# Four rounded pair blocks, a fold by accumulating DMA, and the group's sum on GpSimd

### What is the reference?

```python
def cin(e, filters):                     # e: [1024, 32 fields, 32 width]
    x0 = prev = e
    for W in filters:                    # two layers of 128 maps
        z = einsum('bhd,bmd->bhmd', x0, prev).reshape(b, h * m, d)
        prev = relu(einsum('bpd,pn->bnd', z, W[0]))
        outs.append(prev)
    return concatenate(outs, axis=1).sum(-1)
h = concatenate([cin(e, (filter_0, filter_1)), dense_ctx], axis=1)
h = relu(h @ W_top1 + b_top1)
h = relu(h @ W_top2 + b_top2)
y = h @ W_top3
```

### What was edited?

All four full blocks now go as rounded parts (`ROUNDED = 0`), and their first matmuls are placed after step 4. ScalarE fills its slots in the order of `REGIONS`; the chain of VectorE lies on the slot at `UPPER`. Of the widest fold a DMA adds 896 of 1024 elements per tile in place, as soon as ScalarE has filled a duo; GpSimd adds the remaining 128 with the chain, and folds the rest one duo later, after the next duo's transfer has been issued. After the first duo of a group GpSimd waits for the next group's rests before it folds. ReLU and sum of the four tiles of a group move from VectorE to GpSimd. `filter0_sum` and `twice`, used only at the start, share memory with `total`. The last duo is folded without DMA.

```diff
+REGIONS = (2, 3, 1, 0)
+UPPER = 1024
+FOLDED_FOR = {0: 1, 2: 2, 3: 4}
+POOLINGS = 3
-ROUNDED = 2
-FULL_AFTER, HIGH_AFTER, RESTS_AFTER, LAST_CONTRACT_AFTER = 4, 5, 5, 6
+ROUNDED = 0
+FULL_AFTER, HIGH_AFTER, RESTS_AFTER, LAST_CONTRACT_AFTER = 4, 4, 5, 6
...
-            def fold_duo(bt, g, duo):
...
-                for n, width in enumerate((1024, 512, 256)):
+            def add_by_transfer(n):
+                tiles = scaled[:, n % DUOS, :, :]
+                pool.wait_ge(fill_scaled, (n + 1) * (2 * S_FILLS))
+                pool.dma_start(tiles[:, :, MAPS:UPPER], tiles[:, :, UPPER + MAPS:2 * UPPER],
+                               accum_op=ALU.add).then_inc(transferred[n % DUOS], 16)
+
+            def add_chain(n, width=MAPS):
+                tiles = scaled[:, n % DUOS, :, :]
+                pool.wait_ge(fill_scaled, (n + 1) * (2 * S_FILLS))
+                pool.wait_ge(chain_added, (n + 1) * V_ADDS)
+                nc.gpsimd.tensor_tensor(tiles[:, :, 0:width], tiles[:, :, 0:width], tiles[:, :, UPPER:UPPER + width],
+                                        ALU.add).then_inc(folded, 1)
+
+            def fold_levels(n):
+                G, duo = n // DUOS, n % DUOS
                 tiles = scaled[:, duo, :, :]
+                if n < GROUPS * DUOS - 1:
+                    pool.wait_ge(transferred[duo], (G + 1) * 16)
+                for k, width in enumerate((COLS, 256)):
+                    pool.wait_ge(folded, n * FOLDS + 1 + k)
                     nc.gpsimd.tensor_tensor(tiles[:, :, 0:width], tiles[:, :, 0:width], tiles[:, :, width:2 * width],
                                             ALU.add).then_inc(folded, 1)
...
+            def pool_group(G):
+                tile = total[:, G % 2, :]
...
+                nc.gpsimd.tensor_scalar(out=tile, in0=tile, scalar1=0.0, scalar2=None, op0=ALU.max).then_inc(total_added, 1)
+                nc.gpsimd.tensor_tensor(tile[:, 0:HALF], tile[:, 0:HALF], tile[:, HALF:COLS], ALU.add).then_inc(total_added, 1)
+                nc.gpsimd.tensor_tensor(tile[:, 0:MAPS], tile[:, 0:MAPS], tile[:, MAPS:HALF], ALU.add).then_inc(total_added, 1)
+                nc.gpsimd.tensor_tensor(acc, tile[:, 0:MAPS], acc, ALU.add).then_inc(pooled1_added, 1)
...
-            for n in range(GROUPS * DUOS):
-                fold_duo(n // (GROUPS_OF_BT * DUOS), n // DUOS % GROUPS_OF_BT, n % DUOS)
+            for n in range(GROUPS * DUOS - 1):
+                add_by_transfer(n)
                 first = FIELDS + AHEAD + n * GATHERS
+                if n % DUOS == 0:
+                    for bt, f in rows[first:first + GATHERS]:
+                        gather(bt, f)
+                    if n < (GROUPS - 1) * DUOS:
+                        pool.wait_ge(rests_ready, n // DUOS + 2)
+                    if n:
+                        fold_levels(n - 1)
+                    add_chain(n)
+                    if n:
+                        pool_group(n // DUOS - 1)
+                else:
+                    fold_levels(n - 1)
...
+                    add_chain(n)
+            fold_levels(GROUPS * DUOS - 2)
+            fold_pooled(BATCH_TILES - 1)
+            add_chain(GROUPS * DUOS - 1, UPPER)
+            fold_levels(GROUPS * DUOS - 1)
+            pool_group(GROUPS - 1)
...
-                    if i == 0 and positive(G * DUOS + (duo - 1)):
-                        act.wait_ge(folded, (G * DUOS + (duo - 1)) * FOLDS)
+                    if i == 0 and positive(G):
+                        act.wait_ge(transferred[duo], G * 16)
+                    if i in FOLDED_FOR and positive(G):
+                        act.wait_ge(folded, G * (DUOS * FOLDS) + (FOLDED_FOR[i] + (duo - DUOS) * FOLDS))
...
-                            at = (i * UNIT_H + c) * MAPS
+                            at = (REGIONS[i] * UNIT_H + c) * MAPS
...
-            def pool_total(G, par, j):
-            def pool_group(G):
...
-                        acc = scaled[:, duo, a, 0:MAPS]
+                        acc = scaled[:, duo, a, UPPER:UPPER + MAPS]
...
-                        if positive(G) and step == POOL_TOTAL_DURING and n % 2:
-                            pool_total(G - 1, 1 - par, n // 2)
-                    if positive(G) and step == POOL_TOTAL_DURING:
-                        pool_group(G - 1)
```

More of the change, by code:

```diff
@@ L64 @@
 EARLY_AFTER, TURN_AFTER, TURNED_AFTER = 0, 1, 2
-FIELDS_AFTER, MAPS_AFTER, SPLIT_AFTER, POOL_MAPS_AFTER, POOL_TOTAL_DURING = 4, 6, 6, 7, 5
+FIELDS_AFTER, MAPS_AFTER, SPLIT_AFTER, POOL_MAPS_AFTER = 4, 6, 6, 7
 HALF_TURN_AFTER, HALF_COPY_AFTER = 1, 2
@@ L107, in dlrm_tower @@
         identity = sb("identity", [P, P])
-        filter0_sum = sb("filter0_sum", [P, BLOCKS, MAPS])
         filter1_full = sb("filter1_full", [P, FIELDS * MAPS])
@@ L122, in dlrm_tower @@
         early_t = sb("early_t", [P, P])
-        twice = sb("twice", [P, TILES, 2 * FIELDS])
         repeated = sb("repeated", [P, 2, COLS])
@@ L144, in dlrm_tower @@
         total = sb("total", [P, 2, COLS])
+        no_total = total[:, :, :].rearrange("p a c -> p (a c)")
+        filter0_sum = no_total[:, 0:BLOCKS * MAPS].rearrange("p (t n) -> p t n", t=BLOCKS)
+        twice = no_total[:, BLOCKS * MAPS:BLOCKS * MAPS + TILES * 2 * FIELDS].rearrange("p (j f) -> p j f", j=TILES)
         pooled0_wide = sb("pooled0_wide", [P, BATCH_TILES * COLS])
@@ L174, in dlrm_tower @@
         spread = pb("spread")
-        repeated_half, group_sum = spread[:, 0:HALF], spread[:, HALF:HALF + MAPS]
+        repeated_half = spread[:, 0:HALF]
         turned_fields = maps_sum[:, 0:P]
@@ L224, in dlrm_tower @@
         folded = sem("folded")
+        transferred = [sem(f"transferred{duo}") for duo in range(DUOS)]
         pooled_folded = sem("pooled_folded")
@@ L378, in gather @@
                                         ).then_inc(rows_gathered, 16)
-            def fold_duo(bt, g, duo):
-                G = bt * GROUPS_OF_BT + g
-                before = (G * DUOS + duo) * FOLDS
-                tiles = scaled[:, duo, :, :]
-                pool.wait_ge(fill_scaled, (G * DUOS + duo + 1) * (2 * S_FILLS))
-                pool.wait_ge(chain_added, (G * DUOS + duo + 1) * V_ADDS)
-                for n, width in enumerate((1024, 512, 256)):
-                    if n:
-                        pool.wait_ge(folded, before + n)
+            def add_by_transfer(n):
[3 more added lines that the diff above has]
+                               accum_op=ALU.add).then_inc(transferred[n % DUOS], 16)
@@ L390, in fold_duo @@
                     nc.gpsimd.tensor_tensor(tiles[:, :, 0:width], tiles[:, :, 0:width], tiles[:, :, width:2 * width],
                                             ALU.add).then_inc(folded, 1)
-                pool.wait_ge(folded, before + 3)
+                pool.wait_ge(folded, n * FOLDS + 3)
                 if positive(G - 1):
-                    pool.wait_ge(total_added, (G - 1) * TILES)
-                here = total[:, g % 2, duo * 2 * MAPS:(duo + 1) * 2 * MAPS].rearrange("p (j n) -> p j n", j=2)
+                    pool.wait_ge(pooled1_added, G)
@@ L396, in fold_duo @@
+                here = total[:, G % 2, duo * 2 * MAPS:(duo + 1) * 2 * MAPS].rearrange("p (j n) -> p j n", j=2)
                 nc.gpsimd.tensor_tensor(here, tiles[:, :, 0:MAPS], tiles[:, :, MAPS:2 * MAPS],
                                         ALU.add).then_inc(folded, 1)
+            def pool_group(G):
+                tile = total[:, G % 2, :]
+                steps = G * POOLINGS
+                pool.wait_ge(folded, (G + 1) * (DUOS * FOLDS))
+                nc.gpsimd.tensor_scalar(out=tile, in0=tile, scalar1=0.0, scalar2=None, op0=ALU.max).then_inc(total_added, 1)
+                pool.wait_ge(total_added, steps + 1)
+                nc.gpsimd.tensor_tensor(tile[:, 0:HALF], tile[:, 0:HALF], tile[:, HALF:COLS], ALU.add).then_inc(total_added, 1)
+                pool.wait_ge(total_added, steps + 2)
+                nc.gpsimd.tensor_tensor(tile[:, 0:MAPS], tile[:, 0:MAPS], tile[:, MAPS:HALF], ALU.add).then_inc(total_added, 1)
+                pool.wait_ge(total_added, steps + POOLINGS)
+                pool.wait_ge(pooled1_added, G + 1)
+                acc = pooled1[:, G // GROUPS_OF_BT * MAPS:(G // GROUPS_OF_BT + 1) * MAPS]
+                nc.gpsimd.tensor_tensor(acc, tile[:, 0:MAPS], acc, ALU.add).then_inc(pooled1_added, 1)
@@ L414, in _ @@
                     nc.gpsimd.memset(early_t[0:1, 0:1], 0.0).then_inc(dense_wanted, 1)
-            for n in range(GROUPS * DUOS):
-                fold_duo(n // (GROUPS_OF_BT * DUOS), n // DUOS % GROUPS_OF_BT, n % DUOS)
+            for n in range(GROUPS * DUOS - 1):
+                add_by_transfer(n)
                 first = FIELDS + AHEAD + n * GATHERS
[L418 to L422, removed]
+                if n % DUOS == 0:
[10 more added lines that the diff above has]
+                    fold_levels(n - 1)
+                    if n % (GROUPS_OF_BT * DUOS) == GROUPS_OF_BT * DUOS - 1:
+                        fold_pooled(n // (GROUPS_OF_BT * DUOS))
```

(10 more changed lines are left out.)

### What did one profiled run look like?

One profiled execution on the slowest core, in us unless ns is written; L12 is line 12 of the kernel. 1 busy time (PEld: TensorE's weight loads), 2 busy tenths in 40 slices (PEclk: granted clock), 3 DMA queues, 4 the chain that ended last, 5 costly groups with the idle time before them and its releaser, 6 DMA issues.

```text
span 1736.8 us, 35120 instructions
## 1 busy us (share of the span) xinstructions
PE 1699.4 (98%) x7037; PEld 1312.2 (76%) x7037; DVE 1553.0 (89%) x4777; ACT 1362.2 (78%) x4710; POOL 1501.6 (86%) x791
## 2 busy tenths in 40 slices
PE   2999999999999999999999999999999999999999
PEld 1777777777777777777777777777777777777774
DVE  3799999999999999999999999999999999999983
ACT  2788788878778778877887878878877877887783
POOL 7798999998989989989999899999999987877774
PEclk9999999999999999999999999999999999999999
DMA  4222122122122122122122122212212212212200
GB/s 102 87 82 65 59 81 72 51 81 81 42 80 82 44 79 81 45 79 81 51 73 81 60 63 81 70 53 81 75 49 81 81 43 76 79 42 75 79 1 1
DMA packets 87282, 115.79 MB, mean 67 GB/s; under 512 B 15752, under 2 KB 37576, under 8 KB 87257
## 3 DMA queue, kind: packets, MB, share of 16 engines
q1 hardware_dynamic: 78242, 110.57, 20.0%
q0 software_dynamic: 8192, 4.21, 1.5%
q10 hardware_dynamic: 823, 0.75, 0.1%
HBM read 107.22 MB, written 8.26 MB: 66 GB/s over the span
## 4 chain that ended last, share of the span: by engine, by line
PE 97%; POOL 2%; issue 0%; ACT 0%; DMA 0%; DVE 0%; ACTq 0%; POOLq 0%
PE inner L884 27%; PE inner L882 27%; PE inner L883 27%; PE maps_sum L809 6%; PE maps_sum L822 2%; PE maps_sum L826 2%; PE maps_sum L823 2%; POOL embedded L376 1%; PE maps_sum L804 1%; PE inner L954 1%; PE inner L863 1%; POOL scaled L390 0%; PE inner L947 0%; PE inner L942 0%; PE maps_sum L793 0%
## 5 line engine op out<-in xcount | busy, mean ns | idle before, releaser
L541 ACT ACTIVATE scaled<-inner,fields 128x128 f32<-128x128 f32 x4096 | 1110.7, 382 | 283.5 <-PE inner L884 260.0
L390 POOL TENSOR_TENSOR scaled<-scaled 128x2048 f32<-128x2048 f32 (+2 forms) x384 | 1149.2, 2993 | 132.2 <-DVE scaled L732 108.5
L732 DVE SCALAR_TENSOR_TENSOR scaled<-inner,fields,scaled 128x128 f32<-128x128 f32 x4096 | 1132.6, 345 | 114.5 <-PE inner L884 82.7
L882 PE MATMUL inner<-filter_high,maps_low 128*128 128x512 f32 x2048 | 839.5, 410 | 1.1 <-DVE maps_low L685 1.0
L884 PE MATMUL inner<-filter_high,maps_high 128*128 128x512 f32 x2048 | 809.4, 395 | 0.0
L883 PE MATMUL inner<-filter_low,maps_high 128*128 128x512 f32 x2048 | 807.2, 394 | 0.0
L882 PEld LDWEIGHTS inner<-filter_high,maps_low 128*128 128x128 f32 x2048 | 385.8, 188 | 114.9 <-issue 24.3
L883 PEld LDWEIGHTS inner<-filter_low,maps_high 128*128 128x128 f32 x2048 | 386.4, 189 | 97.8 <-issue 14.8
L884 PEld LDWEIGHTS inner<-filter_high,maps_high 128*128 128x128 f32 x2048 | 385.3, 188 | 90.5
L376 POOL DMA_INDIRECT embedded<-in_tbl,ids_all x256 | 247.7, 967 | 68.7 <-issue 48.1
L673 DVE TENSOR_TENSOR pairs<-pairs,spread 128x1280 f32<-128x1280 f32 x126 | 186.9, 1483 | 0.0
(11 more groups left out here) (85 smaller groups left out, 511.4 us busy)
## 6 DMA issues: line engine op xcount, KB each, us to landing
pairs<-wrapped_fields SPq DMA_DIRECT2D x313, 256.0 KB, 4.4
repeated<-wrapped_fields SPq DMA_DIRECT2D x63, 256.0 KB, 2.9
wrapped_fields<-early_t SPq DMA_DIRECT2D x126, 64.0 KB
embedded<-in_tbl,ids_all POOLq DMA_INDIRECT x256
top<-in_W_top SPq DMA_DIRECT2D x2, 256.0 KB, 8.2
top<-in_W_top SPq DMA_DIRECT2D x1, 512.0 KB, 6.4
pairs<-wrapped_fields ACTq DMA_DIRECT2D x2, 256.0 KB, 4.7
ids_all<-in_ids SPq DMA_DIRECT2D x1, 112.0 KB, 2.3
```

The lines of the kernel that those rows point to most:

```text
L390: nc.gpsimd.tensor_tensor(tiles[:, :, 0:width], tiles[:, :, 0:width], tiles[:, :, width:2 * width], ALU.add).then_inc(folded, 1)
L541: last = nc.scalar.activation(scaled[:, duo, a, at:at + MAPS], s_banks[a][:, c * MAPS:(c + 1) * MAPS], ACT.Copy, scale=fields[:, par, j, i ...
L732: nc.vector.scalar_tensor_tensor(out=acc, in0=v_banks[step % 2 * 2 + a][:, c * MAPS:(c + 1) * MAPS], scalar=fields[:, par, duo * 2 + a, h: ...
L882: nc.tensor.matmul(y[:, :], low, filter1_high[:, cols], start=True, stop=False)
```

### How long did it take before?

| | before |
|---|---|
| time, median of three runs | 1736.94 us (1736.02 to 1736.98) |
| profiled execution: its own time, its span | 1738.54 us, 1736.8 us |
| TensorE busy, of the span | 1699.4 us, 98% |
| VectorE busy | 1553.0 us, 89% |
| ScalarE busy | 1362.2 us, 78% |
| GpSimd busy | 1501.6 us, 86% |
| mean granted TensorE clock | 0.999 |
| DMA, mean | 67 GB/s |
| chain of waits that ended last | TensorE 97%, GpSimd 2% |
| ScalarE rounding, two blocks, one half | 126 instructions of 657 ns |

### What was expected?

The prediction took TensorE to bound the kernel, with 97% of the chain of waits. From 1736.9 us it took 20.8 us for the rounded matmuls and added 1 us for start-up and small stalls: 1717 us, range 1713 to 1732.

### Faster or slower?

Run time went down by 0.89%.

The changed kernel takes 1721.3 us (median of four runs, 1720.77 to 1721.41) against 1736.77 us before: a ratio of 0.9911 with a 95% interval of 0.9894 to 0.9928, 15.5 us faster. The profiled execution took 1721.33 us, with a span of 1719.6 us.

The account below looks back on a forecast made before the run.

Parts of the forecast that it names:

- sign: Whole kernel: faster with a chance of 0.81, within 0.2% with 0.05, slower with 0.14.
- The sum of the loop: TensorE's contraction of the first two pair blocks: 1.72 us becomes 1.39 us, 0.33 us a group, 63 times, 20.8 us.
- longer rests: VectorE, off the path: rests grow from three to five blocks, 1.17 us more, paid for by the ReLU sums leaving it.
- 1.1 us more a group: ScalarE, off the path: some 1.1 us more rounding per group, while busy 20.9 of 26.2 us.
- less loaded: GpSimd: loses the 5.28 us fold twice a group, keeps the 2.41 us one, gains a sum of about 3 us.
- The DMA: Accumulating transfer of 0.9 MB: 3 us, some 9 us if everything moves three times, under a duo's 13 us.
- the folds and the sums: GpSimd's folds and VectorE's ReLU sums: load changes off TensorE's path, with no part in the 20.8 us gain.
- The step that failed: Tail: the group's sum on GpSimd, about 1.6 us longer, inside a wait covered by TensorE's second-layer matmuls.
- start-up and small stalls: Allowance of 1 us added to the forecast time of the whole kernel.
- The feared slow end: Loop: late folds free ScalarE's slots too late, TensorE stands 1 us a group; 42 us more, 1779 us; slower 0.14.

### Why was the prediction right in sign and in range, and what it missed?

The main cause: in place of two fp32 blocks TensorE runs six rounded matmuls in each of 63 groups, and with VectorE and GpSimd relieved all of that shortens the loop. The median group went from 25.78 to 25.45 us, and with the two blocks put back to fp32 in the changed kernel it takes 1741.99 us instead of 1721.3 us, 20.7 us more.

- **The sum of the loop was right.** The prediction took two fp32 blocks at 1.72 us against six rounded matmuls at 0.232 us, 0.33 us a group, 20.8 us. The median group lost 0.33 us (the mean 0.35 us), and the run with the blocks put back shows 20.7 us. Distances of starts were the right measure; recorded lengths (0.59 us a record in fp32, 0.39 us rounded) overlap.
- **VectorE, ScalarE and GpSimd stayed off the path.** TensorE holds 95% of the chain of waits. VectorE was forecast to trade 1.17 us of longer rests for the ReLU sums that leave it: the rests take 2.81 instead of 1.75 us, and VectorE is busy 24.45 us of a 26.2 us stretch against 24.32 us. ScalarE was forecast 1.1 us more a group and got 0.8 (1413.8 us busy against 1362.2). GpSimd was forecast to end less loaded: 1414.7 us busy against 1501.6, though the forecast left out the 1.31 us that each transfer's issue takes and the gathers, which went from 0.97 to 1.45 us in the mean. The DMA was estimated at 3 to 9 us and lands in 7.5 us, under the 13 us of a duo.
- **The prediction treated the folds and the sums as side matters; they are what makes the gain possible.** With the rounding alone the kernel took 1745.5 us, 9 us slower than before: the median group took 25.75 us, about as long as before, and one stall cost 6.5 us. GpSimd then held 45% of the chain, and was busy 63.1 us longer with the same instructions, since VectorE's longer rests held it up: a wide fold took 4.63 us without rests beside it and 7.01 us with them. With the DMA folds but the sums on VectorE, two steps later in the group than before, it took 1749.3 us; with the rounding alone and nearly all of the sums left out, so that VectorE had time, still 1744.3 us. Neither relief alone, as tried, was enough; which part of GpSimd's relief is needed, the DMA, the later fold or the wait that keeps its folds clear of the rests, no run shows. The prediction weighed the engines by busy time and had no term for one holding up another, so that the two reliefs together suffice came out right without having been worked out.
- **The step that failed is the tail.** The prediction put the last group's sum on GpSimd at about 1.6 us more and had it covered by TensorE's matmuls. The sum cost 1.74 us more (3.35 us on GpSimd, 1.61 us on VectorE), but the cover, which is matmuls of the dense layers, had only 0.67 us left: before, the sums were ready 13.06 us behind the loop's last second-layer matmul, and TensorE took them at 13.73 us. And the last fold, for which the prediction had no term, starts 2.76 us later (5.01 against 2.25 us behind the loop), since GpSimd has the duo before it to finish first. Together 4.5 us less 0.67 is the measured wait of 3.71 us within 0.2 us.
- **The clock was not in the sum.** Behind that wait TensorE's granted clock stood at 0.50 and eight matmuls took 5.13 instead of 3.44 us. With the last sum on VectorE the wait was 1.85 us, the clock stayed at 1.00, and the kernel took 1716.97 us; with the last tile's fold there too, no wait was left and it took 1714.81 us. So the tail lost 5.7 us where 1 us was allowed for start-up and small stalls together, which is why 1717 us was 4 us too low.
- **The feared slow end did not come.** The prediction's way to slower was that the folds, waiting for the longer rests and the transfer, free ScalarE's slots too late. The folds do wait for the rests, 45.2 us in total, but ScalarE waits for GpSimd only three times, 2.1 us in all.

On the matmuls themselves the Trainium skill, "FP8 and Floating Point Precision", section "TensorE Precision Notes", says that true fp32 makes four passes through the array. The trace does not record passes, but it fits: 1.72 us for two blocks would be 0.215 us for each of eight. A rounded matmul in the stream costs 0.232 us, a little more than that, so three of them save 0.16 us of a block's 0.86 us and not a quarter.

### What carries over to other kernels?

When one engine bounds a kernel at 97% and the others stand at 78 to 89%, a cut in its work is worth something only with room on the others: try the cut and each relief alone before crediting either. Price the tail apart from the loop, by the slack that the last consumer has there (0.67 us here), not by the share of busy time. A TensorE wait can cost clock on top: 1.7 us behind 3.7 us of wait here.

### What did the runs show of the hardware?

- A longer VectorE instruction with two SBUF inputs lengthens GpSimd's instructions beside it. With rests of 2.82 us a gather took 3.07 instead of 0.97 us. The widest fold took 4.63 us in the mean without rests beside it, 5.99 us with 1.50 us of overlap (rests of 1.75 us) and 7.01 us with 2.52 us of overlap (rests of 2.82 us), so it grows by about the overlap. The Trainium skill, "SBUF — State Buffer", section "Who interferes with whom", says that a VectorE instruction with two SBUF inputs contends with a GpSimd instruction that reads SBUF, and calls the port pair that they share an exclusive lock. The trace agrees: 1.36 us longer for 1.50 us of overlap, 2.38 us for 2.52.
- An accumulating transfer of 0.9 MB from SBUF to SBUF landed in 7.5 us (7.1 to 10.5 us), at 1.31 us of GpSimd for each issue. With two of them a group the mean DMA share of a stretch rose from 0.23 to 0.62 and the landing of the pairs' loads from 4.4 to 8.3 us, and TensorE's loop showed nothing of it.
- After 3.71 us without work TensorE's granted clock was 0.66 in the next 2 us and 0.50 in the 2 us behind. With the rounding alone it was 0.50 in a stretch of 3 us that began 1.6 us after a wait of 3.40 us. After 1.85 us without work it stayed at 1.00.
